# Transposing softmax probabilities by DMA instead of on TensorE in a fused attention and ternary FFN kernel

### What is the reference?

```python
xn = _layernorm(x, axis=-1)
# sliding-window attention, 16 heads of 128, window 2048
q = (xn @ Wq).reshape(b, s, H, Dh); k = ...; v = ...
scores = jnp.einsum('bqhd,bkhd->bhqk', q, k)
mask = (diff < 0) | (diff >= W)
scores = jnp.where(mask[None, None], -jnp.inf, scores)
attn = jax.nn.softmax(scores / np.sqrt(Dh), axis=-1)
s = jnp.einsum('bhqk,bkhd->bqhd', attn, v).reshape(b, s, H * Dh) @ Wo
# ternary FFN on the quantized, normalized xn
g = silu(xq @ sign(W_g).T); u = xq @ sign(W_u).T
g = _silu((g * u) @ sign(W_d).T)
return x + s * g
```

### Which lines change?

One DMA transpose a query tile, issued by ScalarE, carries key tiles 0 to 15 of the normalized probabilities from their buffer to the transposed buffer; key tile 16 is still transposed on TensorE and evicted by VectorE. ScalarE no longer evicts transposes. The exponential of tile j now also waits for the DMA of tile j-2. The value products of a pair stand one query tile later in TensorE's order and wait for the DMAs of both of its tiles, each of which has its semaphore (four in rotation).

```diff
-PARTS = [(0, 8), (8, 16), (16, 17)]
+DT = 16
+PARTS = [(16, 17)]
+NPART = len(PARTS)
...
         if j < 95:
-            for part, m in enumerate((2, 10, 18)):
-                at[4 + 28 * (j + 1) + m] = ("t", j, part)
+            at[4 + 28 * j + 27] = ("d", j)
+            for part in range(NPART):
+                at[4 + 28 * (j + 1) + 18 - 8 * (NPART - 1 - part)] = ("t", j, part)
     for p in range(47):
-        at[4 + 28 * (2 * p + 2) + 23] = ("av", p)
+        at[4 + 28 * (2 * p + 3) + 23] = ("av", p)
...
-        if n < 34 and n % 2 == 1:
-            steps += [("g", n, 0, 4), ("av", (n + 93) // 2), ("g", n, 4, 8)]
+        if 2 <= n <= 34 and n % 2 == 0:
+            steps += [("g", n, 0, 4), ("av", (n + 92) // 2), ("g", n, 4, 8)]
...
             def values(p):
                 h, t0 = p // 4, 2 * (p % 4)
-                e.wait_ge(s_pt, 3 * (2 * p + 2))
+                e.wait_ge(s_pt, NPART * min(2 * p + 3, 128))
+                for j in (2 * p, 2 * p + 1):
+                    e.wait_ge(s_dt[j % 4], 16 * (j // 4 + 1))
...
                 if j >= 2:
-                    e.wait_ge(s_t, 3 * (j - 1))
+                    e.wait_ge(s_t, NPART * (j - 1))
+                    e.wait_ge(s_dt[(j - 2) % 4], 16 * ((j - 2) // 4 + 1))
                 e.activation(AR[:, p0:p0 + KEYS], SC[:, 0:KEYS], AF.Exp, bias=smx[:, c0 + 1:c0 + 2], scale=-1.0,
                              accum_out=smx[:, c0 + 2:c0 + 3]).then_inc(s_exp, 1)
 
-            def evict_part(j, part):
-                r0, r1 = PARTS[part]
-                c0 = pt_col(j % 4)
-                if part == 0 and j >= 4:
+            def transposed_by_dma(j):
+
+                e.wait_ge(s_nrm, j + 1)
+                if j >= 4:
                     e.wait_ge(s_av, j // 2 - 1)
-                e.wait_ge(s_t, 3 * j + part + 1)
-                e.copy(AR[:, c0 + r0 * 128:c0 + r1 * 128], PT[:, 0:(r1 - r0) * 128]).then_inc(s_pt, 1)
+                p0, c0 = p_col(j % 2), pt_col(j % 4)
+                e.dma_start_transpose(out=AR[:, c0:c0 + DT * 128].rearrange("p (r n) -> p r n", n=128),
+                                      in_=AR[:, p0:p0 + DT * 128]).then_inc(s_dt[j % 4], 16)
...
-                elif step[0] == "t" and step[2] < 2:
-                    evict_part(*step[1:])
-                    if step[2] == 1:
-                        exponentials(step[1] + 1)
-                        if step[1] + 1 in (88, 89, 90, 91, 94, 95):
-                            next_sign()
+                elif step[0] == "d":
+                    transposed_by_dma(step[1])
+                    exponentials(step[1] + 1)
+                    if step[1] + 1 in (88, 89, 90, 91, 94, 95):
+                        next_sign()
             for step in beside_gate():
                 if step[0] == "g" and step[3] == DC:
                     n = step[1]
+                    if n <= 32:
+                        transposed_by_dma(95 + n)
                     if n < 32:
                         exponentials(96 + n)
```

More of the change, by code:

```diff
@@ L167, in beside_gate @@
         steps.append(("g", n, 8, 16))
-        if n == 32:
-            steps.append(("last",))
         if n <= 32:
-            steps += [("t", j - 1, 0), ("u", n, 0, 12), ("t", j - 1, 1), ("u", n, 12, 16), ("t", j - 1, 2)]
+            for part, (k0, k1) in enumerate([(0, 12), (12, 16)][2 - NPART:]):
+                steps += [("t", j - 1, part), ("u", n, 0 if part == 0 else k0, k1)]
         else:
@@ L336, in build_program @@
         s_pt = sem("s_pt")
+        s_dt = [sem(f"s_dt{i}") for i in range(4)]
         s_av = sem("s_av")
@@ L445, in bank_free @@
             def bank_free(j, part):
[L448 to L451, removed]
+                if j % 2 == 1 and part == 0 and j >= 3:
+                    e.wait_ge(s_cx, (j - 1) // 2)
+                elif NPART * j + part > 0:
+                    e.wait_ge(s_pt, NPART * j + part)
             def transpose_p(j, part):
@@ L592, in _ @@
                     transpose_p(*step[1:])
-                else:
+                elif step[0] == "av":
                     values(step[1])
@@ L755, in evict_part @@
                     e.wait_ge(s_av, j // 2 - 1)
-                e.wait_ge(s_t, 3 * j + part + 1)
+                e.wait_ge(s_t, NPART * j + part + 1)
                 e.tensor_copy(AR[:, c0 + r0 * 128:c0 + r1 * 128], PT[:, 0:(r1 - r0) * 128]).then_inc(s_pt, 1)
@@ L773, in _ @@
                     maximum(step[1])
-                elif step[0] == "t" and step[2] == 2:
+                elif step[0] == "t" and step[2] == NPART - 1:
                     evict_part(*step[1:])
@@ L861, in _ @@
                     hidden_half(n - 1)
-                if n < 34 and n % 2 == 1:
-                    context((n + 93) // 2)
+                if 2 <= n <= 34 and n % 2 == 0:
+                    context((n + 92) // 2)
                 if n < 32:
@@ L868, in _ @@
                 scaled_gate(n)
-                if n <= 32:
+                if n <= 32 and NPART == 2:
                     evict_part(j - 1, 1)
-                    evict_part(j - 1, 2)
             hidden_half(2 * OP - 1)
```

### What did one profiled run look like?

The page is one execution under the profiler, slowest core; times in us unless marked ns, Lnnn a source line. Parts: engine busy times, 40 slices in busy tenths (PEclk is TensorE's granted clock), DMA queues, the critical chain, the costliest instruction groups (busy, mean ns, idle before and its releaser), DMA issues.

```text
span 2628.2 us, 39250 instructions; the slowest of 8 cores (2604.4 to 2628.2 us)
## 1 busy us (share of the span) xinstructions
PE 2571.2 (98%) x14368; PEld 1297.5 (49%) x14368; DVE 1284.4 (49%) x2114; ACT 1201.1 (46%) x1127; POOL 374.7 (14%) x454
## 2 busy tenths in 40 slices
PE   6988999999999999999999999999999999999999
PEld 3544455555555555555555544444444444444444
DVE  3463255555555555566666432676676661101011
ACT  5665234444444444557677501445454543333231
POOL 0000000000000000000000000445545551000000
PEclk9997889999999999999999999999999999999999
DMA  8732713304242414533333467655665668876581
GB/s 221 206 124 75 176 47 85 89 29 109 66 112 45 107 57 97 133 114 61 81 81 60 98 135 148 116 93 97 116 110 104 113 110 194 189 156 129 119 171 48
DMA packets 114811, 290.46 MB, mean 111 GB/s; under 512 B 10944, under 2 KB 52416, under 8 KB 110144
## 3 DMA queue, kind: packets, MB, share of 16 engines
q0 software_dynamic: 38432, 163.60, 34.4%
q1 hardware_dynamic: 72736, 99.18, 12.9%
q10 hardware_dynamic: 3456, 25.17, 2.9%
HBM read 358.68 MB, written 63.44 MB: 161 GB/s over the span
## 4 chain that ended last, share of the span: by engine, by line
PE 95%; DMA 2%; DVE 1%; ACT 1%; issue 1%; ACTq 0%; DVEq 0%
PE pa L395 13%; PE sc L552 13%; PE sc L619 11%; PE pa L391 9%; PE pa L489 5%; PE pav L425 5%; PE pa L506 5%; PE pa L552 5%; PE sc L418 4%; PE pav L468 4%; PE pa L619 4%; PE sc L395 3%; PE sc L391 3%; PE sc L528 3%; PE pav L552 2%; PE pav L619 2%
## 5 line engine op out<-in xcount | busy, mean ns | idle before, releaser
L1052 ACT ACTIVATE AR<-AR 128x2048 f16<-128x2048 bf16 (+1 forms) x192 | 360.0, 1907 | 295.4 <-DMA AR<-wd 202.8
L1045 ACT COPY AR<-pav 128x1024 bf16<-128x1024 bf16 x190 | 192.3, 1012 | 451.7 <-PE pav L425 451.7
L395 PE MATMUL pa<-AR 128*128 128x512 bf16 x1536 | 375.7, 386 | 0.0
L744 DVE CUSTOM_DVE_ANT_0 sc<-sc,MASK 128x1920 f32<-128x1920 f32 x128 | 277.1, 2165 | 138.8 <-PE sc L418 137.0
L552 PE MATMUL sc<-AR 128*128 128x512 f16 x1552 | 341.3, 379 | 0.0
L619 PE MATMUL sc<-AR 128*128 128x512 bf16 x1280 | 286.5, 379 | 0.0
L391 PE MATMUL pa<-AR 128*128 128x512 bf16 x1152 | 274.5, 379 | 0.0
L1036 ACT ACTIVATE AR<-sc,smx 128x2176 bf16<-128x2176 f32 x128 | 266.1, 2079 | 4.4 <-DVE smx L747 4.0
L552 PEld LDWEIGHTS sc<-AR 128*128 128x128 f16 x1552 | 151.8, 98 | 183.2
L926 DVE TENSOR_TENSOR AR<-AR,SIL 128x512 f32<-128x512 f32 x32 | 22.0, 687 | 396.3 <-ACT SIL L1125 396.3
L395 PEld LDWEIGHTS pa<-AR 128*128 128x128 bf16 x1536 | 142.1, 99 | 141.9 <-issue 23.7
(11 more groups left out here) (121 smaller groups left out, 2937.8 us busy)
## 6 DMA issues: line engine op xcount, KB each, us to landing
AR<-wg POOLq DMA_DIRECT2D x64, 512.0 KB, 5.8
AR<-wu POOLq DMA_DIRECT2D x64, 512.0 KB, 7.8
AR<-wd POOLq DMA_DIRECT2D x64, 512.0 KB, 7.6
AR<-x_tm ACTq DMA_DIRECT2D x16, 1024.0 KB, 7.3
d_v<-AR SPq DMA_DIRECT2D x24, 512.0 KB, 3.2
d_k<-AR SPq DMA_DIRECT2D x24, 512.0 KB, 4.8
AR<-d_k POOLq DMA_DIRECT2D x16, 768.0 KB, 6.9
AR<-d_v POOLq DMA_DIRECT2D x16, 768.0 KB, 8.9
```

The source lines that it names most:

```text
L395: mm = e.matmul(bank, AR[:, w0:w0 + 128], tokens(0, b if kind == "k" else 4 + b, k), start=(k == 0), stop=(k == DC - 1))
L744: chain(e.tensor_tensor_reduce(SC[:, 128:2048], SC[:, 128:2048], MASK[:, 128 * t + 128:128 * t + 2048], -SCALE, 3e38, ALU.add, ALU.min, sm ...
L1052: e.sign(out, AR[:, w0:w0 + 2048]).then_inc(s_sign, 1)
```

### What were the times without the change?

| | us |
|---|---|
| device time, median of 3 runs | 2612.45 |
| its lowest and highest run | 2612.36, 2761.22 |
| span of the profiled execution, slowest core | 2628.2 |
| spans of all eight cores in it | 2604.4 to 2628.2 |
| TensorE matmul busy | 2571.2 (98%) |
| TensorE weight load busy (overlaps matmuls) | 1297.5 (49%) |
| VectorE busy | 1284.4 (49%) |
| ScalarE busy | 1201.1 (46%) |
| GpSimd busy | 374.7 (14%) |

### Did it help?

The edit cost 2.2% of the run time.

| | before | after |
|---|---|---|
| device time, median of 3 runs, us | 2612.45 | 2671.14 |
| lowest and highest run, us | 2612.36, 2761.22 | 2667.55, 2712.25 |
| span of the profiled execution, slowest core, us | 2628.2 | 2666.0 |

The change makes the kernel slower: the ratio is 1.022, 95% interval 1.020 to 1.024. The forecast of 2512 us (2490 to 2640) had the wrong direction.

The account below looks back on a forecast made before the run. TensorE was taken to bound the projection and gate stages; 115 us leaving its chain gave 2497 us, and about 15 us for ScalarE's issue, beginnings and ends gave 2512 us, range 2490 to 2640.

Parts of the forecast that it names:

- What TensorE gives back: TensorE's chain: sixteen of seventeen transposes leave, 0.90 us a query tile, 115 us for 128 tiles, giving 2497 us.
- ScalarE's issue: ScalarE's queue: loses two evictions a tile, gains the issue; about 15 us added for this and for beginnings and ends.
- How long one transpose takes: DMA transpose of 512 KB: three to seven us would be hidden; above about 8 us, transposes would set the pace.
- The way to a slower kernel that was named: Projection stage: small packets make transposes pace it at 9.5 instead of 8.85 us a tile, ending at about 2680 us.

Follow-up runs that it names:

- run 2517: Not a label but a time in us: lowest run, 2516.83 us, of the changed kernel without DMA transposes after the first four query tiles; median 2535.35 us.

### Why was the prediction wrong?

**The cause.** The DMA transposes share the 16 DMA engines with the loads that GpSimd issues for the projections and the FFN, and beside the larger groups of loads they land too late, and their issue holds ScalarE's queue; then the exponential waits for its buffer or for the queue, the scores wait for the exponential, and TensorE stands still. The changed kernel took 2671 us. With most of GpSimd's loads in the two stages cut to a sixteenth of their columns, and nothing else changed, it took 2519 us. The same cut left the kernel before at 2613 us, against 2612. So these loads cost 152 us beside the transposes, and nothing without them.

**What TensorE gives back: right.** The forecast took 0.90 us a query tile from TensorE's chain, 115 us in all, hence 2497 us. In undisturbed stretches two tiles went from 17.7 to 15.9 us, and with GpSimd's loads and SyncE's transfers thinned the kernel reached 2511 us, 102 us under before. With all but the first four transposes left out its median was 2535 us and its lowest run 2517.

**ScalarE's issue: mis-sized, right only while the DMA engines are free.** The forecast let the issue and the two ends of the run cost about 15 us. The issue held ScalarE's queue for 2.2 us in the median, which was mostly hidden, but for up to 22.5 us beside a burst of loads. In the projection stage the issue of transposes was 12.1% of the 790 us of the chain of waits, some 96 us, and 0.8% with GpSimd's loads thinned.

**How long one transpose takes: this step failed.** The forecast took 3.2 us from a plain store of 512 KB and a mean DMA share of 35%, and held that three to seven us would be hidden. The 37 of 128 transposes with no transfer of GpSimd or SyncE in flight landed in 4.3 to 5.8 us, which is within that. But a mean share says nothing on what is in flight at once: the loads come in groups of 1 to 4.7 MB, and transposes that met one took up to 26 us, at the end of the projection stage 39 and 52 us. Of the 128 transposes of the slowest core, 25 took over 12 us, and 23 of these had both a load of GpSimd and a transfer of SyncE in flight beside them. The 21 that met loads of GpSimd but no transfer of SyncE took 10.2 us at most. By an estimate, about 12 us is what two probability buffers hide: the exponential after next is due two tiles, 15.9 us, after the one whose result is being transposed, and some 3.5 us go for the exponential and the normalization ahead of the issue.

The Trainium skill, page "DMA: Bandwidth & Descriptors", section "Rules for kernel authors", says that DMAs issued by different engines all run on the same 16 DMA engines and interleave. The trace agrees: transposes from ScalarE's queue landed in 4.4 us with no load in flight and in 19.0 us beside 4.72 MB from GpSimd's queue (medians of three).

**The way to a slower kernel that was named: the right direction by another mechanism.** It had every transpose take 9.5 us because its 2,048 rows go as packets at 75 ns each. That price came from SyncE's plain transfers, whose packets hold 1.4 KB on average; the transposes' packets of 256 bytes took some 24 ns each between 900 and 921 us. With no load in flight a transpose lands in 4.4 us, issue included, so packets alone do not set the pace; 2680 us came close to the measured 2671 by chance. Its remark that the end comes later if other transfers share the engines is the part that held.

**TensorE's clock followed, it did not lead.** In the projection and gate stages of the changed kernel the granted clock fell only where TensorE had waited. The windows view around one stall (each row gives the stretch, then busy time and number of instructions of TensorE's matmuls, its weight loads, VectorE, ScalarE and GpSimd; the last three columns are granted clock, DMA share, which can pass 1 as it adds up the packets' times, and GB/s):

```profile
865.00:871.00 6.00, 6.00 (x31) 2.76 (x29) 4.04 (x10) 2.16 (x2) 2.25 (x4) 1.00 0.58 154
871.00:895.00 24.00, 14.32 (x78) 7.22 (x76) 8.01 (x15) 2.80 (x3) 0.53 (x1) 0.90 1.07 249
895.00:900.00 5.00, 3.33 (x9) 1.27 (x10) 2.76 (x4) 1.53 (x2) 0.00 (x0) 0.50 0.25 55
900.00:910.00 10.00, 10.00 (x57) 5.37 (x56) 5.62 (x11) 2.17 (x2) 0.00 (x0) 0.97 0.58 92
```

During the wait TensorE was busy for 14.3 of 24 us; the clock stood at 0.50, the lower of its two levels, for the 5 us after it, and was back at 0.97 in the next 10 us. In the kernels with thinned transfers it averaged 1.00 in both stages. So each long stall costs a little more than its own length.

**What stays open.** How the loss divides between the size of the bursts and the mere overlap is not settled: with the projection stage's loads spread over time and all bytes kept, the kernel took 2631 us, 40 us better than the changed one and still 0.8% slower than before. What SyncE's transfers cost beside the full loads is open too, as they were thinned only together with the loads. And nothing here explains why the transposes stayed slow once a burst had nearly drained: from 1127 to 1147 us GpSimd's loads moved 0.09 MB, SyncE's transfers 0.95 MB, and yet the transposes' packets took about 147 ns each. A third probability buffer, or transposes with priority over loads, was not tried.

### What carries over to other kernels?

Moving work from a full engine to the DMA engines pays only if the transfer's latency, and the time of its issue, in the company of everything else in flight, and not its latency alone or the mean DMA share, fit into the slack that the buffers give. Before such a move, take the DMA view of the stretches where large loads are issued, and read from the timeline how many megabytes start together. When a change frees the bounding engine and the time still rises, a run with the suspected competing transfers thinned, beside the same cut in the kernel before, separates contention from the cost of the new operation.

### What did the runs show of the hardware?

- A DMA transpose of 128x2048 bf16 from SBUF to SBUF, with no transfer of GpSimd or SyncE in flight, landed 4.3 us after its issue in the median and 5.8 us at most, 512 KB in all (37 of the 128); a plain store of that size landed after 3.2 us in the kernel before (median of 24).
- The issue of a transpose holds ScalarE's queue for 1.4 us at least and 2.2 us in the median, and for as long as 22.5 us beside a burst of loads (DMA share 1.21 from 1082 to 1105 us), so that later work of ScalarE waits although it does not need that transpose.
- Contention seems to go both ways: the third and fourth gate weights, 512 KB each, landed in 11.0 us (median) in the kernel before and in 38.0 us beside the transposes, and between 1105 and 1147 us of the changed kernel the engines, counted as busy all the time (DMA share 1.32), moved 107 GB/s.
